# Statistics of x in eight parts, another order at the ends of both attentions, and the output weight's product in the first pair's turn

**Profiler page.** One profiled execution on the slowest core, in us unless ns is written; L12 is line 12 of the kernel. 1 busy time (PEld: TensorE's weight loads), 2 busy tenths in 40 slices (PEclk: granted clock), 3 DMA queues, 4 the chain that ended last, 5 costly groups with the idle time before them and its releaser, 6 DMA issues. The chain is left out here.

```text
span 1599.4 us, 39554 instructions
## 1 busy us (share of the span) xinstructions
PE 1518.2 (95%) x12472; PEld 1398.4 (87%) x12473; DVE 1141.2 (71%) x2730; ACT 932.1 (58%) x2277; POOL 825.8 (52%) x766
## 2 busy tenths in 40 slices
PE   6799999999999999799999999999899888999995
PEld 5799999999999999788999999898799767899994
DVE  7788888887888887567777777778877765333553
ACT  4577777777777777444444444444356666755552
POOL 4588888787888888312222222222236664732221
PEclk9899999999999999889999999999999989999998
DMA  5211111111111112120000000000001432422553
GB/s 159 94 64 47 46 46 51 56 54 46 46 46 46 46 47 77 34 87 8 8 7 7 7 7 7 7 13 8 8 28 48 129 113 68 140 80 64 164 176 130
DMA packets 67431, 92.73 MB, mean 58 GB/s; under 512 B 7579, under 2 KB 56095, under 8 KB 67361
## 3 DMA queue, kind: packets, MB, share of 16 engines
q1 hardware_dynamic: 57664, 72.55, 15.3%
q0 software_dynamic: 6816, 16.86, 2.9%
q10 hardware_dynamic: 2880, 2.43, 0.5%
HBM read 59.67 MB, written 33.97 MB: 59 GB/s over the span
## 5 line engine op out<-in xcount | busy, mean ns | idle before, releaser
L1897 POOL TENSOR_TENSOR p<-p,rden 128x512 f32<-128x512 f32 x128 | 130.5, 1041 | 345.6 <-DVE rden L1753 345.5
L1241 POOL TENSOR_TENSOR t<-t 128x384 f32<-128x384 f32 x128 | 152.0, 1197 | 42.9 <-DVE t L1029 42.5
L2319 POOL DMA_INDIRECT ys_dram<-y_out,idx_at x78 | 77.9, 999 | 152.7 <-ACT y_out L2171 137.2
L2243 DVE TENSOR_TENSOR hT_lo<-ring,hT_hi 128x512 fp32r<-128x512 f32 x78 | 53.9, 691 | 143.1 <-ACT hT_hi L2159 139.7
L1641 ACT COPY pT<-ring 128x512 f32<-128x512 f32 x128 | 68.9, 589 | 110.1 <-PE ring L1543 109.7
L743 PE MATMUL ring<-wa_lo,xT_hi 128*128 128x384 f32 (+2 forms) x320 | 126.2, 394 | 5.6 <-ACT qkT L910 3.0
L775 PEld LDWEIGHTS ring<-v,aT 128*128 128x128 f32 x1024 | 123.4, 192 | 2.8 <-issue 1.6
L775 PE MATMUL ring<-v,aT 128*128 128x65 f32 x1024 | 122.3, 273 | 1.7 <-ACT aT L889 1.1
L1247 POOL TENSOR_TENSOR f_sb<-var_y,pow_half 128x8 f32<-128x8 f32 x64 | 114.5, 1788 | 8.8 <-DVE var_y L1059 8.6
L1631 ACT ACTIVATE p<-p 128x512 f32<-128x512 f32 x128 | 81.1, 634 | 63.2 <-DVE p L1742 62.3
L744 PE MATMUL ring<-wa_hi,xT_lo 128*128 128x384 f32 (+2 forms) x320 | 114.8, 359 | 0.0
(11 more groups left out here) (261 smaller groups left out, 5315.9 us busy)
## 6 DMA issues: line engine op xcount, KB each, us to landing
gate_all<-gate_dram SPq DMA_DIRECT2D x32, 512.0 KB, 4.3
in<-xs_dram SPq DMA_DIRECT2D x78, 129.0 KB, 2.1
xs_dram<-zero_row SPq DMA_DIRECT2D x26, 258.0 KB, 4.5
pair<-ys_dram SPq DMA_DIRECT2D x20, 256.0 KB, 3.1
in<-in_ctx SPq DMA_DIRECT2D x16, 256.0 KB, 2.7
w_raw<-in_w SPq DMA_DIRECT2D x8, 512.0 KB, 6.2
xs_dram<-zero_row SPq DMA_DIRECT2D x26, 129.0 KB, 4.8
raw<-in_w SPq DMA_DIRECT2D x1, 3072.0 KB, 11.1
```

Of the source, the lines that this page charges most:

```text
L1241: nc.gpsimd.tensor_tensor(t1[j][:], t1[j][:], t2[j][:], ALU.add).then_inc(rope_added, 1)
L1897: nc.gpsimd.tensor_tensor(p_sb[i][:], p_sb[i][:], rden[:, i, :].rearrange("p (h o) -> p h o", o=1).to_broadcast([P, 4, P]), ALU.mult).then ...
```

**Timings so far.**

| | before |
|---|---|
| median of 3 runs | 1599.21 us |
| lowest, highest | 1596.95, 1599.4 us |
| the profiled execution's own time | 1601.11 us |
| span of the profile | 1599.4 us |
| TensorE busy | 1518.2 us (95%) |
| VectorE busy | 1141.2 us (71%) |
| ScalarE busy | 932.1 us (58%) |
| GpSimd busy | 825.8 us (52%) |
| mean granted TensorE clock | 0.976 |

**Reference program.**

```python
def self_attention(x):                       # x is layer-normed
    qkvg = x @ w_attn                        # q (16 heads), k and v (8 heads), gates
    log_G = cumsum(log_sigmoid(6.906768 + gates))
    s = rope(q) @ rope(k).T / 8
    a = causal(exp(2 * log(abs(s) + 1e-30) + log_G_t - log_G_s - max))
    y = (a @ v) / (sum(a) + 1e-6)
    y = (y - mean(y)) / sqrt(var(y) + 1e-9) * ln_w      # per head
    return y @ w_proj

def cross_attention(x, ctx):                 # x is layer-normed
    p = softmax((x @ w_q) @ (ctx @ w_k).T / 8)
    return (p @ (ctx @ w_v)) @ w_o

def experts(x):                              # x is layer-normed
    top, idx = top_k(x @ gate_w, 2)
    w = softmax(top)
    return sum(w[e] * (silu(x @ w1[e]) @ w2[e]) for e in idx)

x = x + self_attention(norm(x)); x = x + cross_attention(norm(x), ctx); x = x + experts(norm(x))
```

**Patch.**

- Self-attention: mean and variance of x come in eight parts (`stat_parts`) rather than four (`x_parts`), one before the loop and one at the end of each of the turns -1 to 5 on VectorE, with the `x_rstd` step of each on GpSimd. VectorE and GpSimd have their turns up to 6 unrolled, those up to 2 before. In turn 0 the normalised x for turn 1 is made after the first weighing.
- Turn 31 (B - 1): VectorE weighs group 3 and takes the sums of squares (`spread`) ahead of adding the output product.
- Cross-attention: the jobs `wT` and `wG` of the output weight move from the end of "pro" into "first", on TensorE, ScalarE and VectorE.
- The last pair: the scores of quarters 2 and 3 are made earlier, among the products with the weight of v; VectorE's and ScalarE's softmax steps of quarter 2 and VectorE's of quarter 3 move with them; the rows that were sent in quarter 2 are laid out and scattered behind quarter 3.

```diff
         x_parts = [(0, 2), (2, 6), (6, 14), (14, B)]
+        stat_parts = [(0, 2), (2, 6), (6, 10), (10, 14), (14, 18), (18, 22), (22, 27), (27, B)]
+        STAT_PARTS = len(stat_parts)
...
-            def statistics(lo, hi, unroll, steps):
-                with dve.Fori(lo // unroll, hi // unroll) as m:
-                    for u in range(unroll):
-                        last = nc.vector.bn_stats(bn6[:, m * unroll + u, :], x_sb[:, m * unroll + u, 0:D])
-                    last.then_inc(stats_done, 1)
-                dve.wait_ge(stats_done, hi // unroll)
+            def statistics(n):
+                lo, hi = stat_parts[n]
+                steps = 6 * n
+                for b in range(lo, hi):
+                    last = nc.vector.bn_stats(bn6[:, b, :], x_sb[:, b, 0:D])
+                last.then_inc(stats_done, 1)
+                dve.wait_ge(stats_done, n + 1)
...
             dve.wait_ge(x_in[0], 16)
-            statistics(*x_parts[0], 2, 0)
+            statistics(0)
             def split_low(n):
...
-            for it in jobs.turns(dve, LOOP):
+            for it in jobs.turns(dve, (STAT_PARTS - 1, *LOOP[1:])):
                 nxt, cur, rows, out = it.has("xT"), 0 <= it.rep < B, rows_at(it.rep), out_at(it.rep)
...
                     weigh(it, 0)
+                if it.rep == 0:
+                    dve.wait_ge(rstd_done, 2)
+                    normal_x(it, 2)
                 if it.rep == 1:
...
                     sh.split_cross_lo(dve, 0)
+                if it.rep == B - 1:
+                    weigh(it, 3)
+                    for g in range(4):
+                        spread(it, 1, g)
                 if out:
...
                     nc.vector.tensor_tensor(xp, xp, bank[:, 0:DX], ALU.add).then_inc(x_added, 1)
-                if rows and it.rep < B:
+                if rows and it.rep < B - 1:
                     for g in range(4):
                         spread(it, 1, g)
-                if 0 <= it.rep <= 1:
-                    dve.wait_ge(x_in[it.rep + 2], 16)
-                    statistics(*x_parts[it.rep + 2], 2, 12 + 6 * it.rep)
-                if cur:
+                if cur and it.rep != B - 1:
                     weigh(it, 3)
-                if it.m is None and it.rep <= 0:
-                    dve.wait_ge(rstd_done, it.rep + 2)
+                if it.rep == -1:
+                    dve.wait_ge(rstd_done, 1)
                     normal_x(it, 2)
...
                     nc.vector.tensor_scalar(wp_stage, wp_stage, lnw_sb[:, 0:1], float(HD) ** 0.5, ALU.mult, ALU.mult).then_inc(wp_scaled, 1)
+                if 0 <= it.rep < STAT_PARTS - 2:
+                    dve.wait_ge(x_in[2 if it.rep < 2 else 3], 16)
+                    statistics(it.rep + 2)
                 if it.rep == -1:
                     dve.wait_ge(x_in[1], 16)
-                    statistics(*x_parts[1], 2, 6)
+                    statistics(1)
                 if it.m is None and it.rep == 2:
-                    dve.wait_ge(rstd_done, 4)
-                    dve.wait_ge(std_done, 4)
+                    dve.wait_ge(rstd_done, 3)
+                    dve.wait_ge(std_done, 3)
+                if it.m is None and it.rep == STAT_PARTS - 2:
+                    dve.wait_ge(rstd_done, STAT_PARTS)
+                    dve.wait_ge(std_done, STAT_PARTS)
...
             def x_rstd(n):
-                cols = slice(*x_parts[n])
+                cols = slice(*stat_parts[n])
                 pool.wait_ge(x_var_done, n + 1)
...
             x_rstd(0)
-            for it in jobs.turns(pool, LOOP):
+            for it in jobs.turns(pool, (STAT_PARTS - 1, *LOOP[1:])):
                 nxt, cur, rows, out = it.has("xT"), 0 <= it.rep < B, rows_at(it.rep), out_at(it.rep)
...
                     normalise(it, 1, 1)
-                if 0 <= it.rep <= 1:
-                    x_rstd(it.rep + 2)
                 if cur:
                     scale_rows(it, 3)
+                if 0 <= it.rep < STAT_PARTS - 2:
+                    x_rstd(it.rep + 2)
                 if it.rep == B:
...
         jobs = Ring(ring, ring_filled, {
-            "pro": [*next_turn, *columns.JOBS],
-            "first": [n for n in mid if n not in last_turn],
+            "pro": list(next_turn),
+            "first": ["q2", "q3", "wT0", "wT1", "trA0", "trB0", "k2", "k3", "wG0", "AV0", "wT2", "wT3", "xT", "v01", "v11", "cT",
+                      "wG1"] + mid[mid.index("trA1"):],
             "mid": mid,
...
                     pe.wait_ge(columns.done, 2)
+                    pe.wait_ge(sh.cw_done, 4)
                 last = three(bank[:, 0:DX], [((oT_hi[u][:, k, :], oT_lo[u][:, k, :]), weight(3, k, 0, DX)) for k in range(KO)])
...
                 last.then_inc(ring_filled, 1)
+            def turn_weight(it, n):
+                columns.turn(pe, start(pe, it, f"wT{n}"), n).then_inc(ring_filled, 1)
...
                     turn_rows(it, 3)
-                if it.kind == "first":
-                    pe.wait_ge(sh.cw_done, 4)
                 if it.cur:
...
                     project_T(it, "q", 3)
+                if it.kind == "first":
+                    pe.wait_ge(late_in, 16)
+                    turn_weight(it, 0)
+                    turn_weight(it, 1)
                 if it.prev:
...
                     project_T(it, "k", 3)
+                    if it.kind == "first":
+                        columns.multiply(pe, start(pe, it, "wG0"), 0).then_inc(ring_filled, 1)
                     attend(it, 0)
+                    if it.kind == "first":
+                        turn_weight(it, 2)
+                        turn_weight(it, 3)
+                    if it.kind == "last":
+                        scores(it, 2)
                 if it.prev:
...
                     project_v(it, 0, 1)
+                    if it.kind == "last":
+                        scores(it, 3)
                     project_v(it, 1, 1)
...
                     turn_in(it, "c", c_sb, c_in)
+                if it.kind == "first":
+                    columns.multiply(pe, start(pe, it, "wG1"), 1).then_inc(ring_filled, 1)
                 if it.cur:
-                    scores(it, 2)
+                    if it.kind != "last":
+                        scores(it, 2)
                     turn_rows(it, 1)
...
                     attend(it, 1)
-                    scores(it, 3)
+                    if it.kind != "last":
+                        scores(it, 3)
                 if it.cur:
...
                     project_v(it, 1, 0)
-                if it.kind == "pro":
-                    for i in range(2):
-                        for n in (2 * i, 2 * i + 1):
-                            columns.turn(pe, start(pe, it, f"wT{n}"), n).then_inc(ring_filled, 1)
-                        columns.multiply(pe, start(pe, it, f"wG{i}"), i).then_inc(ring_filled, 1)
...
                     take_q(it, 3)
+                if it.kind == "first":
+                    for n in range(2):
+                        columns.take_turn(act, filled(act, it, f"wT{n}"), n)
                 if it.prev:
...
                     expo(it, 1)
+                    if it.kind == "first":
+                        columns.take_hi(act, filled(act, it, "wG0"), 0)
                     take_out(it, 0)
+                    if it.kind == "first":
+                        for n in range(2, 4):
+                            columns.take_turn(act, filled(act, it, f"wT{n}"), n)
                     send(it, 1)
...
                 if it.cur:
+                    if it.kind == "last":
+                        expo(it, 2)
                     take_v(it, 0, 1)
...
                     sh.split_cross_hi(act, 3)
+                if it.kind == "first":
+                    columns.take_hi(act, filled(act, it, "wG1"), 1)
                 if it.cur:
                     take_turn(it, 1)
-                    expo(it, 2)
+                    if it.kind != "last":
+                        expo(it, 2)
                 if it.nxt:
...
                     take_out(it, 1)
-                    send(it, 2)
+                    if it.kind != "last":
+                        send(it, 2)
                 if it.cur:
...
                     take_v(it, 1, 0)
-                if it.kind == "pro":
-                    for i in range(2):
-                        for n in (2 * i, 2 * i + 1):
-                            columns.take_turn(act, filled(act, it, f"wT{n}"), n)
-                        columns.take_hi(act, filled(act, it, f"wG{i}"), i)
+                if it.kind == "last":
+                    send(it, 2)
                 send(it, 3)
...
                     sums(it, 1)
+                    if it.kind == "first":
+                        columns.take_lo(dve, filled(dve, it, "wG0"), 0)
                     take_out(it, 0)
...
                         sh.split_w1_lo(dve, e)
+                if it.kind == "last":
+                    softmax_in(it, 2)
                 if it.prev:
...
                     router_stats(it)
+                if it.kind == "last":
```

(17 more changed lines are left out.)

**Estimate beforehand.** TensorE, busy for 95% of the span, was taken to bound the kernel, so only its idle time and lower-clock time could be won. Terms of 9 + 4 + 2 - 1 = 14 us gave 1585 us, between 1576 and 1594.

**Effect.** Run time went down by 0.74%.

| | before | after |
|---|---|---|
| median | 1598.81 us | 1586.3 us |
| lowest, highest | 1596.95, 1599.4 us | 1584.06, 1586.96 us |
| ratio after / before, 95% interval | | 0.9926, 0.991 to 0.9942 |
| profiled execution's own time | 1601.11 us | 1586.31 us |
| span of the profile | 1599.4 us | 1584.6 us |

The account below looks back on a forecast made before the run.

Parts of the forecast that it names:

- The product's move: Prologue of cross-attention: output weight's product goes into the first turn; its work stays, TensorE idle just 1.7 us: 2 us won.
- The first turns: Start of self-attention, 30 to 90 us: normalised x made earlier, statistics split, some clock regained: 9 us won.
- the early x: Self-attention, turn 0: moving VectorE's normalised x up frees most of TensorE's longest wait, 5.8 us: about 5 us.
- the split burst: Self-attention, turn 1: 18 statistics taking 5.96 us hold up the next turn; split up they fit into slack: about 3 us.
- the rest for the clock: First turns of self-attention: some clock regained, set against four more chains of small operations, within the 9 us; no own size.
- The end of self-attention: TensorE's waits of 1.04 and 3.08 us for GpSimd's normalised rows: earlier sums give back nearly all, 4 us.
- The last pair: End of cross-attention: early scores shorten 5.0 us of waits, later sends cost; loss of 1 us, between gain 3 and loss 5.
- the wait that was named: Last pair: the last layout waits for a send buffer behind the last normalising, ahead of ScalarE's last copies of p.
- The way to the slower side: Strongest slower case: buffer wait, statistics delays in seven turns, only the 5.8 us wait won: 1607 us; chance of slower 0.04.
- 2 us more in each of seven turns: Slower case, self-attention: statistics delay GpSimd and VectorE by 2 us in each of seven turns that are full already.
- The buffer wait: Slower case, end of cross-attention: the wait for a send buffer costs 6 us.

**Why the total was right and most of its parts were not.**

The main cause of the gain is that the output weight's transposes and products left the end of cross-attention's prologue. With this move alone the kernel took 1590.2 us where the kernel before took 1596.4; with the move taken back in the changed kernel it took 1592.8 us, against 1587.6 with it (on another chip). The rest of the gain is small in each part.

- The sum was 14 us and 1585 us; measured were 1586.3 us (12.5 us off) and on another chip 8.4 us off. The range of 1576 to 1594 us held. That the total came out is luck: one term was several times too large, one less than half of what it should be, and their errors offset each other.
- The product's move, said to be worth 2 us because TensorE was idle for just 1.7 us of 680 to 720 us: this is the step that failed. The stretch also stood at a granted clock of 0.87, which was quoted and then priced at nothing, without a reason. In the prologue two chains of transposes and 8-column products with waits of 0.87 and 0.82 us (0.77 in other traces) are followed by half clock: the second product takes 3.55 us and not 1.85, the scores behind it 2.08 and not 1.16, the next projections 4.9 and not 3.05 (693.28 to 698.21 in the kernel before). That makes 4.5 us, and 1.7 us of waits. Every trace with the product in the prologue has this episode (five of five), none with the product between long projections has it (five of five). From the prologue to the second pair's turn, TensorE's idle time fell by just 1.2 us from the kernel before to the changed one (2.7 to 1.5 us), the length by 8.3 us, while the granted clock rose from 0.88 to 1.00. Over this stage, the kernels with another stretch of half clock at the very start of the prologue need 71.9 us with the product there (two traces) and 66.2 to 66.4 without; those without that stretch need 69.4 to 70.0 and 63.6. The move is worth 5.5 to 6.4 us either way. Moved, the short products also have no wait ahead of them, so it isn't separated whether the waits, the short products or both together let the clock fall.
- The first turns, said to be worth 9 us (5 for the early x, 3 for the split burst, the rest for the clock), on the ground that TensorE's wait of 5.8 us for the normalised x would go: this term was sized at several times what it brought. The early x alone brought nothing (1599.05 us against 1596.43, ratio 1.0019, 1.0006 to 1.0031): turn 0 became 3.3 us shorter and turn 1 2.7 us longer, since the scaled weight, ScalarE's copies and the transposed q and k were late in its place. The 5.8 us were one reading of a wait that scatters: two other traces of kernels with the same first turns have 4.8 and 2.5 us. With the split, the start of turn 7 comes at 168.6 to 171.0 us in five traces, without it at 170.1 to 173.1 in five, 2.4 us in the mean; three of these five have the same first turns and spread over 3.1 us. Up to turn 7 TensorE is idle for 24.3 us in the kernel before and for 24.3 us in the changed kernel: the idle time that was to be won is still there, at other places, and what is won is clock (at its lower level for 15.1 us in the mean with the split, 19.8 us without). By the times the size stays open: by itself the whole part gave 1 us (ratio 0.9994, 0.998 to 1.0008), while the changed kernel with the four parts put back took 1592.5 us (0.9986, 0.9967 to 1.0005), 5 to 6 us more than the changed kernel on other chips. In the changed kernel turn 1 keeps stretches of half clock and takes 28.6 us (28.2 before), and the pieces of statistics hold back the low half of the transposed x in turns 3 to 6 (waits of 0.56, 1.11, 0.73 and 0.42 us). What was read as one wait of 5.8 us was the first of several on a full VectorE.
- The end of self-attention, where sums of squares taken ahead of the output product were said to be worth 4 us: the mechanism was right. The waits of 1.04 and 3.08 us became one of 2.2 us, and not nearly zero, because GpSimd's own power, scaling and products still stand between. From turn 30 to the prologue the traces with the new order need 53.6 to 56.5 us and those without 56.6 to 58.3, 2.9 us in the mean (TensorE is idle for 9.8 us of it in the kernel before and 7.5 us in the changed kernel); with this order alone the kernel took 1595.6 us against 1597.1, ratio 0.9989 (0.9974 to 1.0005), about 2 us and not clear of zero.
- The last pair, where earlier scores and later sends were said to cost 1 us together: the wait that was named is there and larger. The fourth layout waits 2.90 us for a scatter that was moved behind the last normalising, then two splits, 1.99 us together, stand ahead of the copies of p, and TensorE idles 6.99 us. Against the shorter waits for p the stage loses 2.1 to 3.4 us (65.7 to 66.1 us without, 68.2 to 69.1 with it). TensorE is idle for 11.0 us of the stage in the changed kernel and for 8.6 us in the kernel before. That is shown by traces; the time with this part taken back (1586.92 us, ratio 0.9933) does not tell it from the changed kernel.
- By the means of these traces the four parts make 2.4 + 2.9 + 5.3 - 2.7 = 7.9 us, near the 8.4 us on the other chip. The profiled executions of the kernel before and the changed one differ by 14.8 us, of which 3 lie in turns 7 to 30, whose code is the same for TensorE: 439.2 us in the kernel before and 436.2 in the changed kernel, but 436.4 to 438.7 in the other eight. That share is scatter. Neither idle time (0.2 to 0.6 us) nor the granted clock (1.00) explains it.
- The way to the slower side was a buffer wait for 6 us, 2 us more in each of seven turns, and only the wait of 5.8 us won. Its terms add up to 1613 us and not to the 1607 us that were given. The buffer wait came about and cost the stage 2.7 us; of the 14 us in seven turns, waits of 2.8 us together were seen in turns 3 to 6.

**What to carry to other kernels.**

A stretch is priced by idle time and by clock together: where the clock row stands below 1 in a stretch that is hardly idle, look for the thin work ahead of it (short products with small waits) and put that work between long products. An input made earlier wins only up to the next input of the same full engine, so read who would be waited for next before pricing a wait. When work is moved behind a step, check the buffers that it frees: here a send that moved by one step put a wait of 2.9 us into ScalarE's list and 7 us into TensorE's, and the stage came out 2.7 us longer, although its scores were earlier. Where single executions scatter by 8 us, compare the same stage over several traces.

**What was not expected of the hardware.**

- The granted clock moves between two levels here: in the kernel before it is 0.50 in 671 to 676 us, where 256-column products start every 0.21 us, and 1.00 from 677, where they start every 0.12 us. These are TensorE's levels of 1.2 and 2.4 GHz. The Trainium skill, page "TensorE: Matmul & The Clock Gate", Part 1, gives the same two levels for an idle and a busy engine; this trace agrees.
- The fall in the prologue of the kernel before comes at 687 us with no long gap ahead of it: what stood there were transposes and 8-column products with waits of 0.87 and 0.82 us, and TensorE was busy for 8.3 of the 10 us from 680.
- Most of the scatter of an unchanged program goes with the clock: on the second chip the nine runs of the changed kernel fell into 1587.2 to 1587.64 us at clocks of 0.981 to 0.983 and 1591.62 to 1593.8 us at 0.977 or 0.978. The Trainium skill says on the same page, in Part 1, that the number of products that one kernel has at the lower clock at its start changes from run to run; these runs agree in that the mean granted clock of the same kernel changes. Three runs of a kernel can't tell 3 us.
